# The weight loads of the routed experts issued from SyncE's queue instead of GpSimd's

**Profile.** One profiled execution on the slowest core, in us unless ns is written; L12 is line 12 of the kernel. 1 busy time (PEld: TensorE's weight loads), 2 busy tenths in 40 slices (PEclk: granted clock), 3 DMA queues, 4 the chain that ended last, 5 costly groups with the idle time before them and its releaser, 6 DMA issues. The chain is left out here.

```text
span 2632.2 us, 25274 instructions
## 1 busy us (share of the span) xinstructions
PE 1460.9 (56%) x7802; PEld 1182.2 (45%) x7802; DVE 1974.8 (75%) x2269; ACT 1509.9 (57%) x2541; POOL 970.8 (37%) x861
## 2 busy tenths in 40 slices
PE   6898111155254254344344244354678899579993
PEld 4665000144243243233233234243577677468883
DVE  4674899999999999999999999999951476301111
ACT  1232667777777777777777777777752332123431
POOL 1200445545545545545545545545530000221112
PEclk7755555566576576576576575566655655589997
DMA  4001400011011011011011011011111000246662
GB/s 96 1 0 36 147 0 0 0 27 45 0 27 46 0 29 44 0 36 36 0 36 36 0 36 36 1 36 37 33 49 37 1 0 1 105 159 248 252 255 80
DMA packets 51116, 132.38 MB, mean 50 GB/s; under 512 B 8743, under 2 KB 31117, under 8 KB 46670
## 3 DMA queue, kind: packets, MB, share of 16 engines
q1 hardware_dynamic: 33918, 59.06, 8.3%
q0 software_dynamic: 8192, 68.12, 6.8%
q10 hardware_dynamic: 8912, 4.09, 0.6%
HBM read 115.18 MB, written 16.07 MB: 50 GB/s over the span
## 5 line engine op out<-in xcount | busy, mean ns | idle before, releaser
L1003 POOL TENSOR_TENSOR moe_less_by<-moe_pairs 128x384 f32<-128x384 f32 (+11 forms) x648 | 800.9, 1236 | 988.9 <-DVE moe_pairs L1385 799.0
L1378 DVE COPY_PREDICATED moe_pairs<-moe_swap,moe_pairs 128x768 f32<-128x768 int32 (+9 forms) x666 | 821.4, 1236 | 37.6 <-ACT moe_swap L1300 36.5
L1385 DVE COPY_PREDICATED moe_pairs<-moe_swap,moe_held 128x768 f32<-128x768 int32 (+14 forms) x666 | 788.1, 1186 | 22.3
L1298 ACT ACTIVATE moe_held<-moe_pairs 128x768 f32<-128x768 f32 (+16 forms) x648 | 641.9, 991 | 251.3 <-DVE moe_pairs L1385 246.6
L1300 ACT ACTIVATE moe_swap<-moe_less_by 128x384 f32<-128x384 f32 (+11 forms) x648 | 378.4, 584 | 174.3 <-POOL moe_less_by L1003 170.8
L1027 PE MATMUL moe_gate_ps<-early_gate_e,normed 97*128 97x384 f32 (+1 forms) x272 | 193.2, 864 | 474.4 <-ACT moe_picked_t L1217 338.0
L1027 PEld LDWEIGHTS moe_gate_ps<-early_gate_e,normed 97*128 97x128 f32 (+1 forms) x272 | 78.4, 318 | 536.4 <-issue 389.4
L1064 PEld LDWEIGHTS moe_mlp_ps<-moe_picked_t,moe_expert_w 96*96 96x96 f32 x1088 | 212.5, 253 | 48.6 <-issue 37.1
L1064 PE MATMUL moe_mlp_ps<-moe_picked_t,moe_expert_w 96*96 96x128 f32 (+1 forms) x1088 | 223.1, 378 | 7.9 <-DVE moe_product L1329 7.7
L1081 PE MATMUL moe_total_ps<-moe_product,moe_expert_w 96*96 96x128 f32 (+1 forms) x1152 | 178.2, 324 | 75.5 <-DVE moe_product L1329 75.5
L1081 PEld LDWEIGHTS moe_total_ps<-moe_product,moe_expert_w 96*96 96x96 f32 x1152 | 171.3, 211 | 77.3 <-DVE moe_product L1329 77.3
(11 more groups left out here) (229 smaller groups left out, 2080.7 us busy)
## 6 DMA issues: line engine op xcount, KB each, us to landing
ex_w<-in_ex_w POOLq DMA_DIRECT2D x34, 1764.5 KB, 9.9
moe_expert_w<-in_expert_w SPq DMA_DIRECT2D x72, 576.0 KB, 4.3
x_slots<-zeros SPq DMA_DIRECT2D x1, 4992.0 KB, 17.3
y_slots<-zeros SPq DMA_DIRECT2D x1, 4992.0 KB, 33.3
ex_x<-x_slots POOLq DMA_DIRECT2D x34, 96.0 KB, 7.6
y_slots<-ex_y ACTq DMA_DIRECT2D x34, 96.0 KB, 1.7
patches<-in_patches SPq DMA_DIRECT2D x2, 864.0 KB, 9.2
out<-ex_h_rows SPq DMA_DIRECT2D x2, 384.0 KB, 3.0
```

The source lines that it names most:

```text
L1003: nc.gpsimd.tensor_tensor(less_by[g][:, 0:columns(t, stage)[0]], high[:, 0], low[:, 0], ALU.subtract).then_inc(compared, 1)
L1298: nc.scalar.activation(held[g][:, :, 0:moved], low, ACT.Copy).then_inc(marked, 1)
L1378: last = nc.vector.copy_predicated(part_of(low, ks), mask, part_of(high, ks))
L1385: last = nc.vector.copy_predicated(part_of(high_live, ks), mask, part_of(held[g][:, :, 0:moved], ks))
```

**Starting point.**

| what | before |
|---|---|
| time, median of 3 runs | 2634.79 us |
| the profiled execution's own time / its span | 2633.86 / 2632.2 us |
| first weight load issued on GpSimd (L1590) | 2284.57 us |
| first and last scatter issued on GpSimd (L1597) | 2288.93 and 2310.47 us |
| first transpose of the loop (L1659) | 2319.92 us |
| TensorE busy, 2450 to 2500 us | 46.78 of 50 us |
| DMA engines busy, 2450 to 2500 us | 0.65 at 247 GB/s |
| issue to landing of a weight load, median | 9.9 us |

**Task.**

```python
scores = jax.nn.softmax(xt @ gate_w.T, axis=-1)
topk_w, topk_idx = jax.lax.top_k(scores, TOPK)          # 2 of 32 experts
topk_w = topk_w / (topk_w.sum(-1, keepdims=True) + 1e-20)
gelu = lambda v: jax.nn.gelu(v, approximate=False)
h = gelu(jnp.einsum('nd,edh->enh', xt, W1) + b1[:, None, :])    # 192 -> 512
h = gelu(jnp.einsum('enh,ehg->eng', h, W2) + b2[:, None, :])    # 512 -> 512
z = jnp.einsum('eng,egb->enb', h, W3) + b3[:, None, :]          # 512 -> 64
out_all = jnp.einsum('enb,ebo->eno', z, Wl) + bl[:, None, :]    # 64 -> 192
sel = jnp.take_along_axis(out_all.transpose(1, 0, 2), topk_idx[:, :, None], axis=1)
y = (sel * topk_w[:, :, None]).sum(axis=1)
```

**Change tried.** The four first weight loads leave GpSimd's program and stand in SyncE's, behind the same wait for `plan`; SyncE no longer waits there for the clearing of the slots, which GpSimd still does. In the loop SyncE gets the same loop and the same conditions as GpSimd, reads the expert's number, waits for the buffer and issues the weight load. GpSimd keeps the wait and the load of the token rows. Sizes, buffers and semaphores stay as they are.

```diff
--- before.py
+++ after.py
@@ -1458,7 +1458,11 @@
             with nc.Block() as block:
                 @block.sync
                 def _(sp):
-                    sp.wait_ge(keep["slots_cleared"], 32)
+                    sp.wait_ge(planned, 1)
+                    for u in range(AHEAD):
+                        expert = sp.value_load(plan[0:1, u:u + 1], min_val=0, max_val=E1 - 1)
+                        sp.dma_start(w[u][:, :], dram["ex_w"][bass.ds(expert, 1), :, :].rearrange(
+                            "e p n -> (e p) n")).then_inc(w_in[u], 16)
 
                 @block.tensor
                 def _(pe):
@@ -1584,11 +1588,6 @@
                 def _(pool):
                     pool.wait_ge(keep["slots_cleared"], 32)
 
-                    pool.wait_ge(planned, 1)
-                    for u in range(AHEAD):
-                        expert = pool.value_load(plan[0:1, u:u + 1], min_val=0, max_val=E1 - 1)
-                        pool.dma_start(w[u][:, :], dram["ex_w"][bass.ds(expert, 1), :, :].rearrange(
-                            "e p n -> (e p) n")).then_inc(w_in[u], 16)
                     pool.wait_ge(slotted, 1)
                     for k in range(2):
                         for r in range(RT):
@@ -1624,6 +1623,17 @@
                 def _(sp):
                     sp.dma_start(z[BOT:BOT + 1, :], dram["ones"][:, 0:P]).then_inc(ones_in, 16)
                     sp.wait_ge(ones_in, 16)
+                    used = sp.value_load(plan[0:1, BLOCKS:BLOCKS + 1], min_val=1, max_val=BLOCKS)
+                    with sp.Fori(1, STEPS) as i:
+                        for v in range(0, AHEAD, 2):
+                          with sp.If(used > i * AHEAD + v):
+                            for u in (v, v + 1):
+                                at = i * AHEAD + u
+                                expert = sp.value_load(plan[0:1, bass.ds(at, 1)], min_val=0, max_val=E1 - 1)
+
+                                sp.wait_ge(made4, START + at)
+                                sp.dma_start(w[u][:, :], dram["ex_w"][bass.ds(expert, 1), :, :].rearrange(
+                                    "e p n -> (e p) n")).then_inc(w_in[u], 16)
 
                 @block.gpsimd
                 def _(pool):
@@ -1635,11 +1645,7 @@
                           with pool.If(used > i * AHEAD + v):
                             for u in (v, v + 1):
                                 at = i * AHEAD + u
-                                expert = pool.value_load(plan[0:1, bass.ds(at, 1)], min_val=0, max_val=E1 - 1)
-
                                 pool.wait_ge(made4, START + at)
-                                pool.dma_start(w[u][:, :], dram["ex_w"][bass.ds(expert, 1), :, :].rearrange(
-                                    "e p n -> (e p) n")).then_inc(w_in[u], 16)
                                 pool.dma_start(x_b[u][:, :], x_slots[bass.ds(at * P, P), :]).then_inc(x_in[u], 16)
 
                     for u in range(2):
```

**Estimate beforehand.** The prediction took GpSimd to bound the stretch between router and loop, and TensorE the loop. Only the scatters' earlier start counted: 2634.8 less 3.0 gave about 2631.8 us, a gain of 0.11%, range 2628.3 to 2635.5 us.

**Effect.** Run time stayed within half a per cent, down by 0.21%.

| | before | after |
|---|---|---|
| time, median of 21 runs each | 2632.59 us (2625.62 to 2636.55) | 2627.06 us (2623.05 to 2628.48) |
| ratio after / before, 95% interval | | 0.9979 (0.9973 to 0.9986) |
| span of the profiled execution | 2632.2 us | 2623.9 us |

The kernel got faster by 0.21%, some 5.5 us: the way that was forecast, but nearly twice as far, and the time lies under the range of 2628.3 to 2635.5 us.

What follows compares the result with a forecast made beforehand.

Steps and rivals of the forecast that it cites:

- GpSimd bounds the stretch between router and loop, and the scatters, no longer behind four weight loads, move ahead by about 3 us: Between router and loop: first scatter starts 0.4 to 0.6 us after its slots, near 2285.9, moving all that follows about 3 us.
- The gap of 5.88 us from the last scatter to the token loads stays: Ahead of the loop: token loads can start only 5.88 us after the last scatter, and the whole chain just moves ahead.
- The loop gains nothing: In the loop: TensorE bounds, busy 46.78 of 50 us, so quicker landing or GpSimd's saved issue time is worth nothing.
- three blocks of 8 us: In the loop: a weight load is issued about this far ahead of its use and lands in 9.9 us.
- The stretch after the loop stays as it is: After the loop, up to the kernel's end: no change in time was forecast.
- SyncE's queue might be too slow for the loop: In the loop: at 137 GB/s blocks take 13.2 us, not 8.0, total about 2790 us; held unlikely (slower by over 0.2%: 0.10).

**Why the prediction was half right.**

The main cause of the measured 5.5 us is two shares of like size, both from taking transfers off GpSimd: its scatters start 2.63 us sooner after their slots are written, and its drains at the ends of the loop's and the router's block take 2.45 and 0.33 us less. Together that is 5.41 us of the 5.65 us that the stage got shorter in the traces.

- **GpSimd bounds the stretch between router and loop, and the scatters, no longer behind four weight loads, move ahead by about 3 us.** Right in kind. The first scatter started 0.96 us after the slots in place of 3.59, not the 0.4 to 0.6 us that was estimated, so the move is 2.63 us; with the first four loads back on GpSimd it was 3.58 us again. The scatters' pace stayed: 22.60 us for the 18, against 22.44.
- **The gap of 5.88 us from the last scatter to the token loads stays.** It did not: 5.21 us. 0.33 us of it is the drain that closes the router's block, 1.859 us after 22 transfers and 1.527 us after 18. The other 0.35 us, and the 0.46 us that the first transpose came sooner, go with the loop's loads: with only these moved the gap was 5.52 us although the drain took 1.857 us, and the transpose came 2.29 us behind the token loads, against 2.66 before and 2.20 after. What makes them shorter is not shown.
- **The loop gains nothing.** Right. From first transpose to last copy it took 274.62 us against 274.56, with the DMA engines at 0.66 of their time in place of 0.65 and TensorE at full clock, both from 2450 to 2500 us. One reading behind it was too large: in the kernel before, the loads that GpSimd issued at 2336.51 and 2338.62 us were first used at 2354.87 and 2360.81, so some 18 and 22 us ahead and not three blocks of 8 us. With 9.1 us to landing that still left room.
- **The stretch after the loop stays as it is.** This is the step that failed. The gap from the last copy to the first gather fell from 10.31 to 7.83 us. It had been put at no change without a reason. The view of idle times names TensorE's sequencer as the releaser of the gather, which is only the last hand-over. Behind it stood GpSimd's DRAIN, 5.285 us before and 2.837 us after, and it is paid by the transfer: 64 in the loop's block before, 34 after. With only the loop's loads moved, the drain took 2.840 us and the gap 8.06 us, while the front kept its 3.58 us. With the token loads cut in halves, same rows and bytes, it grew to 5.617 us. With all loads left on GpSimd and one more drain put behind its loop, where GpSimd is idle, the last drain took 40 ns, the gap 7.11 us, and the kernel ran at 0.9984 of before (0.9975 to 0.9993). On drains, the Trainium skill's page "VectorE: DVE Perf Modes", section "The DRAIN you can't avoid", tells of boilerplate drains of about 12 ns, constant on all five engines, from a kernel's preamble and postamble. At the end of the loop's block ScalarE's and TensorE's drains are of that order (8 ns) and GpSimd's is not, so that figure does not price a drain at a block's end; the measurement decides.
- **SyncE's queue might be too slow for the loop.** It was not: with issue on SyncE the 34 weight loads landed in 10.0 us by the median, with issue on GpSimd in 9.9 us, and the 30 of the loop in 9.1 us with either.
- **The time.** Of the 4.7 us between the forecast 2631.8 and the measured 2627.06 us, 2.2 us come from the start: the first three runs of the kernel before gave 2634.79 us, the 21 runs 2632.59 us. The rest is the gain, forecast at 3.0 and measured at 5.5 us: the scatters gave 2.63 us of the 3.0, and the drains, put at nothing, gave 2.78 us.

**What to carry to other kernels.**

Here a transfer issued from GpSimd was paid twice: at its issue, and again with 82 ns at the drain of GpSimd that closed the block, where that drain lay on the path. Count GpSimd's transfers per block of the program, and look at the DRAIN rows on the line that closes it before a gap there is called fixed. What cannot leave GpSimd's queue can be drained in an idle stretch ahead of the block's end, which here took 3.20 us off the gap behind the loop, against 2.25 us with only the loop's loads moved; below that the next engine out of its loop sets the end.

**What the runs showed of the hardware.**

- At the end of a block whose transfers have all landed, GpSimd's DRAIN goes by the number of transfers that it issued since its last one, 82 ns each from 18 to 68, with transfers of 48 to 1764.5 KB. With none since the last one it took 40 ns. Where work was under way it took longer: 9.18 us for the drain added behind the loop, with 64 transfers of which the last two had not landed.
- With the weight loads on SyncE, ScalarE's small result stores in the loop (96 KB) land 10.2 us after issue by the median of all 34, in place of 1.7 us before, though the two engines issue from queues of their own: one queue grew from 59.06 to 120.49 MB with the change, while another, of 4.09 MB, kept its size. The median of before hides that 15 of the 34 stores took 7.5 to 7.9 us there already. The traces show the order. Before, ScalarE issued a store 0.1 us ahead of GpSimd's weight load; the first store of a pair, with no load under way, landed in 1.7 us, and the second, 2 us behind the first load, only after that load had landed. After, 30 of the 34 are issued 0.4 us behind a weight load and land only after that load. It cost nothing here: the loop took as long as before. Why a store waits for a load of another queue was not tried.
- The weight loads landed no faster from SyncE's queue than from GpSimd's (10.0 against 9.9 us, and 9.1 us from either in the loop), while the issue itself took 0.34 us on SyncE and 0.53 us on GpSimd. The Trainium skill's page "DMA: Bandwidth & Descriptors", section "Issuing engine by pattern", calls the SyncE and ScalarE path generally faster; for loads of this size the trace bears that out for the issue and not for the landing.
